# A routed 1x1-convolution layer on one core: half of the high part of x is copied by GpSimd

## Chip, cores and metric

One core of one Trainium2 chip. The metric is the device time of one launch in microseconds (us); the kernel before took 2839.08 us as the median of three runs (2838.49 to 2840.7). All engines below are those of this one core: TensorE (PE, its weight loads PEld), VectorE (DVE), ScalarE (ACT), GpSimd (POOL) and the queue of SyncE (SP), which issues every transfer of x and of the output.

## What is computed

x is 32 images of 256 channels of 80 x 80, float32. The reference, cut to what matters:

```
x_in   = silu(bn1(w1 @ x))                    # 256 -> 128 channels, per pixel
logits = x_in @ router_w.T + router_b         # 4 experts
wd     = the softmax weights of the top 2 experts, divided by their sum
ye     = silu(ebn_e(ew[e, :, :, 1, 1] @ x_in))   # the center tap only, each e of 4
mix    = sum over e of wd[e] * ye[e]
out    = silu(bn3(w3 @ mix)) + x              # 128 -> 256 channels
```

## The kernel before

The 204,800 pixels are cut into 400 chunks of 512. With 256 channels on 128 partitions a chunk of x is two blocks of 512 columns, 1024 in all, side by side in `x_ring`. The batch norms are folded into weights and shifts at the start. To keep float32 precision, every value that goes into a matmul is split into a high part of the type fp32r and a low part, the remainder; a product of two such values is three matmuls (high x high, low weight x high, high weight x low), in `product` (L775 to L782, matmul at L781).

Every engine runs its own step function once per chunk step s, in a fixed order written out by hand, and works on chunks at different distances ahead of or behind s; semaphores hold the engines together. For the part around the change:

- ScalarE's step (L533): silu of expert 0 and of expert 1 (`expert_silu`, L499), silu of output half 0 (`output_silu`, L517, chunk s-2), the high part of the mix (`high_mix`, L509), **the high part of x of chunk s+5** (`high_x`, L444), the copy of the logits (`copy_logits`, L466, even steps only), silu of expert 2, tanh of the gap (`gap_tanh`, L479, odd steps only), silu of output half 1, silu of expert 3, two small gate copies, silu of the tokens (`token_silu`, L450), the high part of the tokens (`high_tokens`, L458), the signs (L472).
- GpSimd's step (L421): two small gate operations (`side_gate`: `part_sum` L380 and `logits` L384 on even steps, `signed_tanh` L389 and `half_more` L395 on odd ones), the residual addition of chunk s-2 (`residual`, L410, 1024 columns, waits for both output silus of that chunk), and **x_lo of chunk s+5** (`split_x`, L402, 1024 columns).
- TensorE's step (L859), 36 matmuls: expert 0, expert 1, output half 0 (chunk s-2), the spread of gate 0 (`spread`, L835), expert 2, the router of chunk s+3 (L804, L806), expert 3, spread 1, output half 1, spread 2, the first convolution of chunk s+4 (`conv`, writes ps_tok, waits for `x_lo_made` at L787), spread 3. Expert e waits until the silu of expert e-2, taken round over the chunks, has emptied its bank of ps_y (L815).
- VectorE's step (L729) multiplies and adds the experts (L699, L706), makes the low parts of tokens and mix (L689, L712), and computes the gates in between; `diff` (L632, even steps) waits for ScalarE's copy of the logits, `gap` (L659) is in odd steps.

The gates are computed for two chunks at once, so that the pattern repeats every two steps. `x_hi` and `x_lo` have two buffers each, by the parity of the chunk; whoever writes `x_hi` waits until the first convolution of two chunks earlier is done.

Of the kernel before, what the change touches and what calls it, by code (L numbers as in the profile page):

```python
# [10 lines left out]
ACT = mybir.ActivationFunctionType  # L11
# [53 lines left out]
def moe_conv_kernel(  # L65
# [28 lines left out]
    KC = C1 // P  # L94
# [18 lines left out]
    with ctx:  # L113
        def sb(name, shape, dt=F32):
            return ctx.enter_context(nc.sbuf_tensor(name, shape, dt))

        def sem(name):
            return ctx.enter_context(nc.semaphore(name))


        x_ring = sb("x_ring", [P, KC, RING * PIECE])
        out_ring = sb("out_ring", [P, CO, RING * PIECE])
        x_hi = sb("x_hi", [P, 2, KC, CHUNK], F32R)
# [81 lines left out]
        w_ready = sem("w_ready")  # L205
        x_loaded = [sem(f"x_loaded{n}") for n in range(RING)]
        out_free = [sem(f"out_free{n}") for n in range(RING)]
        x_hi_made = sem("x_hi_made")
        x_lo_made = sem("x_lo_made")
        conv_done = sem("conv_done")  # L210
        tok_silu = sem("tok_silu")
# [31 lines left out]
        def shifted(i, o, n, by):  # L243
            return i, o + by, None if n is None else n + by

        def exists(n):
            return n is None or 0 <= n < n_chunks

        def has_before(n, least):

            return n is None or n >= least

        def count(i, o, each=1, plus=0):

            return i * (each * PERIOD) + (each * o + plus)

        def pairs(i, o, each=1, plus=0):

            return i * (each * PAIRS) + (each * (o // 2) + plus)

        def made(i, o, name):

            return pairs(i, o, len(GATE_OPS), GATE_AT[name])

        def side_made(i, o, name):

            return pairs(i, o, len(SIDE_OPS), SIDE_AT[name])
# [6 lines left out]
        def rounds(i, o):  # L274

            return i + o // PERIOD

        def pieces_of(o):

            at = o % PERIOD * CHUNK  # L280
            return sorted({at // PIECE, (at + CHUNK - 1) // PIECE})

        def place(o):

            at = o % PERIOD * CHUNK
            return slice(at, at + CHUNK)

        def run_steps(engine, step, lead_in):

            for s in range(-LEAD, 0):  # L290
                lead_in(0, s, s)
            for s in range(n_chunks + LAG):
                step(s // PERIOD, s % PERIOD, s)
# [51 lines left out]
        @block.gpsimd  # L345
        def _(pool):

            nc.gpsimd.memset(ident[:, :], 0.0).then_inc(consts_made, 1)
            nc.gpsimd.memset(select[:, :, :], 1.0).then_inc(consts_made, 1)
            nc.gpsimd.memset(half[:, :], 0.5).then_inc(consts_made, 1)  # L350
            nc.gpsimd.memset(tie[:, :, :], -TINY).then_inc(consts_made, 1)
            nc.gpsimd.memset(gate_parts[:, :, :], 0.0).then_inc(consts_made, 1)
            nc.gpsimd.memset(router_both[:, :].bitcast(F32), 0.0).then_inc(consts_made, 1)
            nc.gpsimd.memset(router_hi[:, :].bitcast(F32), 0.0).then_inc(consts_made, 1)
            pool.wait_ge(consts_made, 7)
            nc.gpsimd.affine_select(out=ident[:, :], in_=ident[:, :], compare_op=ALU.not_equal, fill=1.0, base=0,
                                    pattern=[[-1, P]], channel_multiplier=1).then_inc(consts_made, 1)

            nc.gpsimd.affine_select(out=tie[:, :, :], in_=tie[:, :, :], compare_op=ALU.is_gt, fill=0.0, base=0,
                                    pattern=[[1, E], [-1, E]], channel_multiplier=0).then_inc(consts_made, 1)  # L360

            for_parts = select[:, :, :].rearrange("p (q e) m -> p q e m", q=QUARTERS)
            nc.gpsimd.affine_select(out=for_parts, in_=for_parts, compare_op=ALU.is_ge, fill=0.0, base=0,
                                    pattern=[[-BLOCK, QUARTERS], [-PARTS, E], [0, P]], channel_multiplier=1)\
                .then_inc(consts_made, 1)
            pool.wait_ge(consts_made, 10)
            nc.gpsimd.affine_select(out=for_parts, in_=for_parts, compare_op=ALU.is_ge, fill=0.0, base=PARTS - 1,
                                    pattern=[[BLOCK, QUARTERS], [PARTS, E], [0, P]], channel_multiplier=-1)\
                .then_inc(consts_made, 1)

            def side_gate(i, o, n, turn):


                if not exists(n) or turn >= len(SIDE_TURNS[o % 2]):
                    return
                name = SIDE_TURNS[o % 2][turn]
                if name == "part_sum":

                    pool.wait_ge(gate_step, made(i, o, "turned_logits"))
                    nc.gpsimd.tensor_tensor(part_sum[:, :, :], turned_logits[:, :, 0:E],  # L380
                                            turned_logits[:, :, E:2 * E], ALU.add).then_inc(side_step, 1)
                elif name == "logits":
                    pool.wait_ge(side_step, side_made(i, o, "part_sum"))
                    nc.gpsimd.tensor_tensor(logits[:, :, :], part_sum[:, :, :],  # L384
                                            rb[:, :].unsqueeze(1).broadcast_to(G8), ALU.add).then_inc(side_step, 1)
                elif name == "signed_tanh":
                    pool.wait_ge(sign_made, pairs(i, o, 1, 1))
                    pool.wait_ge(tanh_made, pairs(i, o, 1, 1))
                    nc.gpsimd.tensor_tensor(signed_tanh[:, :, :], half_sign[:, :, :],  # L389
                                            tanh_gap[:, :].unsqueeze(2).broadcast_to(G8), ALU.mult)\  # L390
                        .then_inc(side_step, 1)
                elif name == "half_more":

                    pool.wait_ge(side_step, side_made(i, o, "signed_tanh"))
                    nc.gpsimd.tensor_tensor(half_more[:, :, :], signed_tanh[:, :, :],  # L395
                                            half[:, :].unsqueeze(2).broadcast_to(G8), ALU.add).then_inc(side_step, 1)

            def split_x(i, o, n):

                if exists(n):  # L400
                    pool.wait_ge(x_hi_made, count(i, o, 1, 1))
                    nc.gpsimd.tensor_tensor(x_lo[:, o % 2], x_ring[:, :, place(o)], x_hi[:, o % 2].bitcast(F32),  # L402
                                            ALU.subtract).then_inc(x_lo_made, 1)

            def residual(i, o, n):

                if exists(n):
                    for j in range(CO):
                        pool.wait_ge(out_silu[j], count(i, o, 1, 1))
                    nc.gpsimd.tensor_tensor(out_ring[:, :, place(o)], out_ring[:, :, place(o)],  # L410
                                            x_ring[:, :, place(o)], ALU.add).then_inc(res_added, 1)

            def lead_in(i, o, n):
                def at(by):
                    return shifted(i, o, n, by)

                side_gate(*at(2), 0)
                side_gate(*at(2), 1)
                split_x(*at(5))

            def step(i, o, n):  # L421
                def at(by):
                    return shifted(i, o, n, by)

                side_gate(*at(2), 0)
                side_gate(*at(2), 1)
                residual(*at(-2))
                split_x(*at(5))

            run_steps(pool, step, lead_in)  # L430

        @block.scalar
        def _(act):
# [3 lines left out]
            def high_x(i, o, n):  # L437

                if exists(n):
                    for ring in pieces_of(o):  # L440
                        act.wait_ge(x_loaded[ring], rounds(i, o) * 16 + 16)
                    if has_before(n, 2):
                        act.wait_ge(conv_done, count(i, o - 2, 1, 1))
                    nc.scalar.activation(x_hi[:, o % 2], x_ring[:, :, place(o)], ACT.Copy).then_inc(x_hi_made, 1)  # L444

            def token_silu(i, o, n):

# [455 lines left out]
```

## Time and profile before

| | |
|---|---|
| median of three runs | 2839.08 us (2838.49 to 2840.7) |
| the profiled execution, its own time | 2840.0 us |
| its span in the profile | 2838.3 us |
| mean granted TensorE clock | 0.996 |
| PE busy | 2795.6 us (98%) |
| DVE busy | 2672.6 us (94%) |
| ACT busy | 2621.7 us (92%) |
| POOL busy | 2110.2 us (74%) |
| HBM read, written | 212.36 MB, 209.72 MB |

Busy times are of one profiled execution. A matmul's record overlaps the next one's, so what a matmul costs is the distance from its start to the next start. A start that follows the end of another instruction closely shows either that the engine was not free before, or that a semaphore released it; the timelines below name a releaser where the engine had been idle.

### The profile page before, as it was taken

How to read it: one execution, taken by the hardware profiler on the slowest of the kernel's cores; microseconds unless marked ns; L12 is line 12 of the kernel's file. 1: busy time of each engine (PE TensorE's matmuls, PEld its weight loads, DVE VectorE, ACT ScalarE, POOL GpSimd, SP SyncE). 2: the span in 40 equal slices, each digit the busy share in tenths (PEclk: the TensorE clock that was granted, in tenths of full speed). 3: DMA queues.
4: the chain of work that ended last, by engine and by line, in shares of the span. 5: the costliest groups of instructions: out<-in, count | busy, mean ns of one | idle time of the engine just before them, and what ended most of it. 6: DMA issues, size and time to landing. Idle time of an engine off the chain costs nothing.

```text
span 2838.3 us, 50563 instructions
## 1 busy us (share of the span) xinstructions
PE 2795.6 (98%) x14409; PEld 2064.3 (73%) x14409; DVE 2672.6 (94%) x6036; ACT 2621.7 (92%) x5003; POOL 2110.2 (74%) x1615
## 2 busy tenths in 40 slices
PE   5999999999999999999999999999999999999998
PEld 4777777777777777777777777777777777777775
DVE  5999999999999999999999999999999999999997
ACT  5999999999999999999999999999999999999997
POOL 4777777777777777777777777777777777777775
PEclk9999999999999999999999999999999999999999
DMA  3444444444444444444444444444444444444443
GB/s 112 149 149 155 153 154 151 149 155 153 156 150 149 153 154 156 151 149 153 155 155 152 149 149 149 149 149 149 151 155 154 155 149 149 156 153 155 149 149 112
DMA packets 179227, 425.33 MB, mean 150 GB/s; under 512 B 14213, under 2 KB 14601, under 8 KB 178953
## 3 DMA queue, kind: packets, MB, share of 16 engines
q1 hardware_dynamic: 178952, 422.11, 44.6%
q8 instruction: 119, 1.95, 0.3%
q14 instruction: 156, 1.27, 0.1%
HBM read 212.36 MB, written 209.72 MB: 149 GB/s over the span
## 4 chain that ended last, share of the span: by engine, by line
PE 98%; DVE 1%; issue 0%; ACT 0%; SPq 0%; DMA 0%; POOLq 0%; POOL 0%; DVEq 0%; ACTq 0%
PE ps_y L781 39%; PE ps_out L781 20%; PE ps_tok L781 19%; PE ps_gate L835 13%; PE ps_logits L806 3%; PE ps_logits L804 3%; DVE ps_gate L699 0%; DVE tok_lo L689 0%; DVE mix_lo L712 0%; DVE w_scaled L581 0%; DMA rw_raw<-in_L_conv_router_w_dram 0%; POOLq L113 0%; DVE wT_lo L588 0%; DVE bn_scale L575 0%; DVE ps_gate L706 0%
## 5 line engine op out<-in xcount | busy, mean ns | idle before, releaser
L410 POOL TENSOR_TENSOR out_ring<-out_ring,x_ring 128x1024 f32<-128x1024 f32 x400 | 962.5, 2406 | 326.1 <-ACT out_ring L517 321.5
L499 ACT ACTIVATE y<-ps_y,shift 128x512 f32<-128x512 f32 x1600 | 1058.7, 693 | 1.6 <-PE ps_y L781 0.7
L402 POOL TENSOR_TENSOR x_lo<-x_ring,x_hi 128x1024 fp32r<-128x1024 f32 x400 | 964.9, 2412 | 11.4 <-ACT x_hi L444 11.4
L699 DVE TENSOR_TENSOR ps_gate<-y,ps_gate 128x512 f32<-128x512 f32 x1200 | 826.8, 689 | 80.5 <-PE ps_gate L835 79.6
L781 PE MATMUL ps_y<-tok_hi,wT_hi 128*128 128x512 f32 x1600 | 697.5, 436 | 0.4 <-ACT y L499 0.4
L835 PE MATMUL ps_gate<-gates_T,select 128*128 128x256 bf16 x3200 | 627.3, 278 | 4.0 <-DVE acc L706 3.3
L781 PE MATMUL ps_y<-tok_lo,wT_hi 128*128 128x512 f32 x1600 | 628.8, 393 | 0.0
L781 PE MATMUL ps_y<-tok_hi,wT_lo 128*128 128x512 f32 x1600 | 627.7, 392 | 0.0
L517 ACT ACTIVATE out_ring<-ps_out,shift 128x512 f32<-128x512 f32 x800 | 554.1, 693 | 5.6 <-PE ps_out L781 5.6
L706 DVE TENSOR_TENSOR acc<-ps_gate,acc 128x512 f32<-128x512 f32 x800 | 548.5, 686 | 0.1
L835 PEld LDWEIGHTS ps_gate<-gates_T,select 128*128 128x128 bf16 x3200 | 184.5, 98 | 438.4 <-issue 323.8
L444 ACT ACTIVATE x_hi<-x_ring 128x1024 fp32r<-128x1024 f32 x400 | 428.8, 1072 | 1.7 <-DMA x_ring<-in_x_dram 1.7
L781 PE MATMUL ps_out<-mix_hi,wT_hi 128*128 128x512 f32 x800 | 349.8, 437 | 2.9 <-ACT out_ring L517 1.7
L781 PEld LDWEIGHTS ps_y<-tok_lo,wT_hi 128*128 128x128 f32 x1600 | 300.2, 188 | 68.4
L781 PE MATMUL ps_tok<-x_hi,wT_hi 128*128 128x512 f32 x800 | 347.3, 434 | 0.6 <-DVE router_both L603 0.6
L781 PEld LDWEIGHTS ps_y<-tok_hi,wT_hi 128*128 128x128 f32 x1600 | 303.6, 190 | 25.6 <-ACT y L499 0.7
L781 PEld LDWEIGHTS ps_y<-tok_hi,wT_lo 128*128 128x128 f32 x1600 | 305.6, 191 | 19.0
L781 PE MATMUL ps_out<-mix_lo,wT_hi 128*128 128x512 f32 x800 | 318.1, 398 | 0.0
L781 PE MATMUL ps_tok<-x_hi,wT_lo 128*128 128x512 f32 x800 | 315.2, 394 | 0.0
L781 PE MATMUL ps_tok<-x_lo,wT_hi 128*128 128x512 f32 x800 | 313.9, 392 | 0.0
L781 PE MATMUL ps_out<-mix_hi,wT_lo 128*128 128x512 f32 x800 | 313.8, 392 | 0.0
L450 ACT ACTIVATE ps_tok<-ps_tok,shift 128x512 f32<-128x512 f32 x400 | 264.2, 661 | 37.4 <-PE ps_tok L781 10.7
(75 smaller groups left out, 4252.1 us busy)
## 6 DMA issues: line engine op xcount, KB each, us to landing
x_ring<-in_x_dram SPq DMA_DIRECT2D x320, 640.0 KB, 5.2
out_dram<-out_ring SPq DMA_DIRECT2D x320, 640.0 KB, 3.6
ew_raw<-in_L_conv_ew_dram SPq DMA_DIRECT2D x1, 2304.0 KB, 10.6
w_raw<-in_L_conv_w_dram SPq DMA_DIRECT2D x2, 128.0 KB, 10.8
bn_v<-in_L_conv_bn_v_dram SPq DMA_DIRECT2D x1, 0.5 KB
bn_v<-in_L_conv_ebn_v_dram SPq DMA_DIRECT2D x1, 2.0 KB
bn_v<-in_L_conv_bn_v_dram SPq DMA_DIRECT2D x1, 1.0 KB
bn_g<-in_L_conv_bn_g_dram SPq DMA_DIRECT2D x1, 0.5 KB
```

The source lines that it names most:

```text
L402: nc.gpsimd.tensor_tensor(x_lo[:, o % 2], x_ring[:, :, place(o)], x_hi[:, o % 2].bitcast(F32), ALU.subtract).then_inc(x_lo_made, 1)
L410: nc.gpsimd.tensor_tensor(out_ring[:, :, place(o)], out_ring[:, :, place(o)], x_ring[:, :, place(o)], ALU.add).then_inc(res_added, 1)
L444: nc.scalar.activation(x_hi[:, o % 2], x_ring[:, :, place(o)], ACT.Copy).then_inc(x_hi_made, 1)
L450: nc.scalar.activation(ps_tok[:, :], ps_tok[:, :], ACT.Silu, bias=shift[:, 0:1]).then_inc(tok_silu, 1)
L499: nc.scalar.activation(y[:, e], ps_y[:, e % 2], ACT.Silu, bias=shift[:, 1 + e:2 + e])\
L517: nc.scalar.activation(out_ring[:, j, place(o)], ps_out[:, :], ACT.Silu, bias=shift[:, 1 + E + j:2 + E + j]).then_inc(out_silu[j], 1)
L699: nc.vector.tensor_tensor(where, y[:, e], ps_gate[:, bank(o, e)], ALU.mult).then_inc(mix_step, 1)
L706: nc.vector.tensor_tensor(where, ps_gate[:, bank(o, e)], acc[:, e - 1], ALU.add).then_inc(mix_step, 1)
L781: last = nc.tensor.matmul(where, w, v, start=(t == 0), stop=(t == len(terms) - 1))
L804: nc.tensor.matmul(ps_logits[:, 0:HALF], router_both[:, weights], tok_hi[:, o % TOK_SLOTS, tokens], start=(q == 0), stop=False)
L806: last = nc.tensor.matmul(ps_logits[:, 0:HALF], router_hi[:, weights], tok_lo[:, o % TOK_SLOTS, tokens], start=False, stop=(q == QUARTERS ...
L835: last = nc.tensor.matmul(ps_gate[:, bank(o, e), part * HALF:(part + 1) * HALF], select[:, (o % 2 * 2 + part) * E + e], gates_T[:, o // 2 ...
```

## The change

The high part of x is made by two engines. ScalarE copies only the first block (512 of the 1024 columns). GpSimd copies the second block itself, right before it computes x_lo, after the same waits that ScalarE has (the pieces of x landed, the convolution of two chunks earlier done). The semaphore `x_hi_made` becomes two, one per block, and x_lo waits for both.

```diff
-        x_hi_made = sem("x_hi_made")
+        x_hi_made = [sem(f"x_hi_made{k}") for k in range(KC)]
...
+            def high_x(i, o, n):
+
+                if exists(n):
+                    for ring in pieces_of(o):
+                        pool.wait_ge(x_loaded[ring], rounds(i, o) * 16 + 16)
+                    if has_before(n, 2):
+                        pool.wait_ge(conv_done, count(i, o - 2, 1, 1))
+                    nc.gpsimd.tensor_copy(x_hi[:, o % 2, 1], x_ring[:, 1, place(o)]).then_inc(x_hi_made[1], 1)
+
             def split_x(i, o, n):
 
                 if exists(n):
-                    pool.wait_ge(x_hi_made, count(i, o, 1, 1))
+                    for k in range(KC):
+                        pool.wait_ge(x_hi_made[k], count(i, o, 1, 1))
                     nc.gpsimd.tensor_tensor(x_lo[:, o % 2], x_ring[:, :, place(o)], x_hi[:, o % 2].bitcast(F32),
                                             ALU.subtract).then_inc(x_lo_made, 1)
...
                 side_gate(*at(2), 0)
                 side_gate(*at(2), 1)
+                high_x(*at(5))
                 split_x(*at(5))
...
                 residual(*at(-2))
+                high_x(*at(5))
                 split_x(*at(5))
...
-                    nc.scalar.activation(x_hi[:, o % 2], x_ring[:, :, place(o)], ACT.Copy).then_inc(x_hi_made, 1)
+                    nc.scalar.activation(x_hi[:, o % 2, 0], x_ring[:, 0, place(o)], ACT.Copy).then_inc(x_hi_made[0], 1)
```

## Rows read from the trace of the kernel before

**Rows 1.** The page: the chain that ended last, shares of the span by engine

```profile
PE 98%; DVE 1%; issue 0%; ACT 0%; SPq 0%; DMA 0%; POOLq 0%; POOL 0%; DVEq 0%; ACTq 0%
```

**Rows 2.** Windows: stretch, then busy us (instructions) of each engine, clock, DMA, GB/s

```profile
100.00:1400.00 1300.00, 1300.00 (x6726) 961.59 (x6724) 1241.61 (x2802) 1222.30 (x2335) 981.75 (x749) 1.00 0.46 151
1400.00:2780.00 1380.00, 1380.00 (x7139) 1020.74 (x7138) 1317.95 (x2976) 1297.27 (x2480) 1042.42 (x793) 1.00 0.46 152
```

**Rows 3.** Groups by line: busy us, mean ns of one, idle before and releaser

```profile
L444 ACT ACTIVATE x_hi<-x_ring 128x1024 fp32r<-128x1024 f32 x400 | 428.8, 1072 | 1.7 <-DMA x_ring<-in_x_dram 1.7
L402 POOL TENSOR_TENSOR x_lo<-x_ring,x_hi 128x1024 fp32r<-128x1024 f32 x400 | 964.9, 2412 | 11.4 <-ACT x_hi L444 11.4
```

**Rows 4.** Timeline of POOL, one odd and one even step: start us, us

```profile
1409.19 2.42 POOL L402 TENSOR_TENSOR x_lo<-x_ring,x_hi 128x1024 fp32r<-128x1024 f32 x1
1411.60 0.25 POOL L380 TENSOR_TENSOR part_sum<-turned_logits 128x32 f32<-128x32 f32 x1
1411.93 0.24 POOL L384 TENSOR_TENSOR logits<-part_sum,rb 128x32 f32<-128x32 f32 x1
1413.73 2.41 POOL L410 TENSOR_TENSOR out_ring<-out_ring,x_ring 128x1024 f32<-128x1024 f32 x1 [1.56 <-ACT out_ring L517]
1416.10 2.41 POOL L402 TENSOR_TENSOR x_lo<-x_ring,x_hi 128x1024 fp32r<-128x1024 f32 x1
1420.18 0.24 POOL L389 TENSOR_TENSOR signed_tanh<-half_sign,tanh_gap 128x32 f32<-128x32 f32 x1 [1.67 <-ACT tanh_gap L479]
```

**Rows 5.** Groups by line, POOL in the first 10 us: one-input and no-input operations

```profile
L353 POOL MEMSET router_both<- 128x640 f32 x1 | 0.6, 635 | 0.0
...
L356 POOL TENSOR_SCALAR_AFFINE_SELECT ident<-ident 128x128 f32<-128x128 f32 x1 | 0.3, 292 | 0.2 <-POOL router_hi L354 0.2
L359 POOL TENSOR_SCALAR_AFFINE_SELECT tie<-tie 128x16 f32<-128x16 f32 x1 | 0.2, 215 | 0.0
L348 POOL MEMSET ident<- 128x128 f32 x1 | 0.2, 204 | 0.3 <-POOLq L892 0.3
```

**Rows 6.** Timeline of ACT from the even step's copy of the logits on

```profile
1412.20 0.20 ACT L466 ACTIVATE ps_gating<-logits 128x32 f32<-128x32 f32 x1 [0.27 <-POOL logits L384]
1412.34 0.67 ACT L499 ACTIVATE y<-ps_y,shift 128x512 f32<-128x512 f32 x1
1412.91 0.68 ACT L517 ACTIVATE out_ring<-ps_out,shift 128x512 f32<-128x512 f32 x1
1413.48 0.69 ACT L499 ACTIVATE y<-ps_y,shift 128x512 f32<-128x512 f32 x1
1414.31 0.66 ACT L450 ACTIVATE ps_tok<-ps_tok,shift 128x512 f32<-128x512 f32 x1
1415.00 0.60 ACT L458 ACTIVATE tok_hi<-ps_tok 128x512 fp32r<-128x512 f32 x1
...
1415.57 1.27 ACT L499 ACTIVATE y<-ps_y,shift 128x512 f32<-128x512 f32 x2
```

**Rows 7.** The waits of the whole span: us in total, times, longest us

```profile
ACT ps_gating L466 <- POOL logits L384: 60.9, 192, 8.2
```

**Rows 8.** Timeline of the weight loads: experts 1 and 2, convolution of the odd step

```profile
1414.81 0.19 PEld L781 LDWEIGHTS ps_y<-tok_hi,wT_hi 128*128 128x128 f32 x1
...
1416.55 0.19 PEld L781 LDWEIGHTS ps_y<-tok_hi,wT_hi 128*128 128x128 f32 x1
...
1419.59 0.19 PEld L781 LDWEIGHTS ps_tok<-x_hi,wT_hi 128*128 128x128 f32 x1
```

**Rows 9.** Timelines of DVE and PEld near the start: a wait and its release

```profile
24.00 0.69 DVE L689 TENSOR_TENSOR tok_lo<-ps_tok,tok_hi 128x512 fp32r<-128x512 f32 x1 [4.34 <-ACT tok_hi L458]
...
24.75 0.19 PEld L804 LDWEIGHTS ps_logits<-tok_hi,router_both 128*128 128x128 f32 x1 [2.83 <-DVE tok_lo L689]
```

**Rows 10.** Timeline of DVE: `diff` of the even step, a mul of the odd one

```profile
1412.67 0.29 DVE L632 TENSOR_TENSOR ps_gating<-ps_gating,logits 128x128 f32<-128x128 f32 x1
...
1419.03 0.70 DVE L699 TENSOR_TENSOR ps_gate<-y,ps_gate 128x512 f32<-128x512 f32 x1 [0.40 <-PE ps_gate L835]
```

## The prediction

> **What bounds the kernel now.** I read the page first. PE is busy for 98% of the span and makes 98% of the chain that ended last, with no other engine over 1% [rows 1]. That is a share, so I asked for windows next: in the 2680 us from 100 to 2780 PE is busy every microsecond, at the full granted clock, while POOL is busy for 981.75 of 1300 us and ACT for 1222.30 [rows 2]. TensorE has no hole there. So nothing that another engine does less of can shorten the steady part, and the change can only be free or cost something; it costs as soon as one result reaches TensorE after the moment at which TensorE asks for it. The question is how much slack each such result has now. For that I read the timelines of one pair of steps, since the pattern repeats every two steps. A pair lasts 13.92 us: a step issues 36 matmuls (12 of the experts, 6 of the outputs, 8 of the spreads, 4 of the router, 6 of the convolution), and 6726 of them in 1300 us [rows 2] are 186.8 steps of 6.96 us. In what follows "9.19" stands for 1409.19 us, and so on.
>
> **What ScalarE saves.** Its copy shrinks from 1024 to 512 columns. It takes 1072 ns [rows 3]; the copy of 512 columns to the same type takes 0.60 us [rows 6]. That frees some 0.47 us per step, 188 us over 400 steps. Where does it go? In the even step the next ScalarE instruction in order is the copy of the logits, and it already waits for GpSimd: 0.27 us here, 192 times in the run [rows 6, 7]. Saved time in front of a wait makes the wait longer and nothing else. In the odd step the next waiting instruction is the tanh, which waits for VectorE. I count the saving as nothing.
>
> **What GpSimd gets.** 400 copies of 512 columns, each in front of x_lo, and x_lo has to wait for it. The trace has no such copy. Bounds from rows 5: a memset of 128 columns takes 204 ns and of 640 takes 635 ns, 0.84 ns per column, so 512 columns that are only written would take 0.53 us. An affine select reads one input and writes one output: 215 ns for 16 columns and 292 ns for 128, 0.69 ns per column, 0.56 us for 512; with the memset's 0.84 ns it would be 0.61 us, and I take 0.64 us as the end on that side. From above, the two-input subtraction: 2412 ns for 1024 columns and 250 ns for 32, (2412 - 250) / 992 = 2.18 ns per column [rows 3, 4], so 1.30 us for 512. From below, a line through the origin at 0.84 ns per column is 0.43 us. I take 0.56 us, the affine select's value, the row nearest in kind. That the output is fp32r adds nothing: x_lo is written as fp32r at 2.41 us and the residual as float32 at the same 2.41 us [rows 4].
>
> The Trainium skill, page "GPSIMD Engine Reference", section 3.1, says that a simple body bound by its read and write ports needs 1.03 cycles per element, 0.44 us for 512 at 1.2 GHz as an estimate without a fixed part, and in the same place it reports 769 ns for 512 elements of a real loop; by the first the sum below would be nothing, by the second some 64 us. The rows contain the fixed part, so I go by them.
>
> Independent instructions on GpSimd start 0.04 us before the one ahead has ended (13.73 + 2.41 = 16.14, the next starts at 16.10). A dependent one starts 0.08 us after it (11.60 + 0.25 = 11.85, `logits` at 11.93) [rows 4]. So the copy moves x_lo by 0.56 + 0.08 = 0.64 us. The waits that come with it cost nothing: the convolution of two chunks earlier is over before the residual starts, and the x pieces were already needed by ScalarE's copy, which runs earlier for the same chunk. GpSimd has the room in sum, 1.7 us idle per step; the order is what matters.
>
> **Where it lands: first ring.** In the odd step x_lo ends at 9.19 + 2.42 = 11.61 and `part_sum`, next in the queue, starts at 11.60: back to back [rows 4]. With the copy, `part_sum`, `logits` and ScalarE's copy of the logits (released at 12.20, 0.03 us after `logits` ended) move by 0.61 us. Everything behind it on ScalarE moves too: silu of expert 2, of output half 1 and of expert 3 run at intervals of 0.57 us. Then comes the token silu, which has 0.26 us of play (13.48 + 0.57 = 14.05, it starts at 14.31), tok_hi, the signs and the silu of the next chunk's expert 0 at 15.57 [rows 6]. That one thus moves by 0.61 - 0.26 = 0.35 us and ends at 15.57 + 0.69 + 0.35 = 16.61. TensorE needs it to empty the bank for expert 2, whose weight load starts at 16.55 [rows 8]. A wait ended 0.06 us after the releasing instruction (24.00 + 0.69 = 24.69, load at 24.75) [rows 9]. So the load would start at 16.67, **0.12 us late**. The silu of expert 3 ends at 13.48 + 0.69 + 0.61 = 14.78, plus 0.06 is 14.84 against the load of expert 1 at 14.81 [rows 8]: 0.03 late, contained in the 0.12.
>
> Is it repeated? The odd step of GpSimd begins with a wait for the tanh, 1.67 us [rows 4], which hangs on VectorE's mul that waits for TensorE's spread [rows 10]. So each pair starts again from a point on TensorE, and each pair loses the 0.12. VectorE's `diff` moves from 12.67 to about 13.04 (12.20 + 0.20 + 0.61 + 0.03), 0.37 us, and it has 0.40 us of idle before the mul at 19.03 [rows 10]; it is just covered. Without that cover (a copy over about 0.59 us) the delay would enter the same ring by another way.
>
> **Second ring.** The residual of the even step waits for the silu of output half 1 [rows 4], which has moved by 0.61; its own copy adds 0.64. x_lo ends at 16.10 + 2.41 + 1.25 = 19.76, plus 0.06 is 19.82; the convolution's weight load is at 19.59 [rows 8]: 0.23 us late. This path runs from a point in one odd step to a point after it in the next odd step, and returning to the start takes a second pair, so it costs 0.23 per two pairs, 0.115 per pair. Both rings run at the same time; the period is set by the longer, not by their sum.
>
> **The sum.** 0.12 us per pair of 13.92 us, over the stretch from about 60 to 2780 us, 195 pairs: 23.4 us. In the lead-in ScalarE's shorter copy may give back half a microsecond once; the tail has no copy. 2840.0 + 23 = 2863.4 for the profiled execution's own time (its span 2838.3 plus 1.7). The median of the runs is 0.9 us lower, so I predict 2862.5 us, 0.8% more. With a copy of T us the loss per pair is T - 0.44 by the first ring and about the same by the second: T = 0.43 us gives none, 0.53 gives 17 us (2857), 0.64 gives 39 us (2878), 0.80 gives 70 us (2909), 1.30 gives 168 us (3007).
>
> **The rivals.** (a) **Slack that I do not see, or a shorter copy: no change**, 2839 (2836 to 2844). The loss is a difference of small numbers; a copy of 0.44 us, or 0.1 us of play in one link of ScalarE's chain (its instructions move closer when nothing holds them), takes it away. For it: PE has no hole now, and no result has been late in 2680 us [rows 2]. Against it: both rings, worked out from different rows, come out positive. It decides at a shift of 0.49 us of the logits' copy. The skill's 1.03 cycles per element belong here. (b) **A slow copy**, 0.8 us or more: 2900 to 3007. For it: GpSimd's two-input operations are at 2.18 ns per column. Against it: the memset and the affine select are at 0.84 and 0.69 [rows 5]. VectorE's cover of 0.40 us is then gone and the whole ring, `diff` to gap to tanh to residual to x_lo, is the bound. (c) **Faster**: ScalarE, 92% busy, is what holds TensorE in ways that the profile hides, and 188 us less of it help. The gapless PE of rows 2 excludes it for the steady part; what is left is the lead-in, 1 or 2 us at most, 2838.
>
> **How the numbers follow.** My forecast (a copy of 0.5 to 0.75 us, 2845 to 2900) has 0.62, rival (a) 0.28, (b) 0.07, (c) 0.03. About 0.2%, 5.7 us, is what a measurement of this kernel can tell from no change. Faster by more: 0.03. Within: the 0.28 of (a), 0.28. Slower: 0.62 + 0.07 = 0.69. The range reaches down to (a), at 2838, and up to a copy of 0.75 us, 2840 + 195 x 0.31 = 2900; I cut it at 2895, which leaves out (b), (c) and a sliver of the forecast.
>
> **What would show it.** In the profile after: POOL copies of 512 columns at about 0.56 us; ScalarE's wait for `logits` grown from 0.3 to about 1.4 us (0.47 saved, 0.61 added), some 270 us in total; waits of PE or PEld for y (L499) and for x_lo (L402), which the list now lacks, of about 0.12 us and 0.23 us; a period of some 14.04 us; PE under full busy share in the steady windows. If the copy takes 0.56 us and PE still has no hole, the slack was misjudged; if it takes 0.8 us or more, only the term was. If ScalarE's wait for `logits` grows by the saved 0.47 us alone, the first ring does not exist.

## The result, and the profile after

The changed kernel takes 2888.64 us (2887.89 to 2888.93, four runs) against 2839.55 us before (2838.49 to 2840.7, four runs): 49 us more, ratio 1.0172, interval 1.0155 to 1.019. Forecast were 2862.5 us. The direction and the place were right; the loss is twice what the sum gave.

GpSimd's groups by line, each shape apart, in the changed kernel (x_lo is now L412, the residual L420, the new copy L405):

```profile
L412 POOL TENSOR_TENSOR x_lo<-x_ring,x_hi 128x1024 fp32r<-128x1024 f32 x400 | 963.4, 2409 | 61.8 <-ACT x_hi L456 3.5 <-POOL x_hi L405 0.9
L405 POOL CAST x_hi<-x_ring 128x512 fp32r<-128x512 f32 x400 | 245.6, 614 | 5.9 <-PE ps_tok L793 5.9
```

The copy takes 614 ns, where the sum had 560. Beside it is a second surprise: GpSimd sat idle for 61.8 us in front of x_lo, some 0.14 us each time, and only 4.4 of them have a releaser. The subtraction itself has not become slower (2412 ns before, [rows 3]). GpSimd's timeline of one odd and one even step, the twin of [rows 4]:

```profile
1403.00 2.41 POOL L420 TENSOR_TENSOR out_ring<-out_ring,x_ring 128x1024 f32<-128x1024 f32 x1
1405.35 0.62 POOL L405 CAST x_hi<-x_ring 128x512 fp32r<-128x512 f32 x1
1406.12 2.41 POOL L412 TENSOR_TENSOR x_lo<-x_ring,x_hi 128x1024 fp32r<-128x1024 f32 x1
1408.49 0.25 POOL L380 TENSOR_TENSOR part_sum<-turned_logits 128x32 f32<-128x32 f32 x1
1408.82 0.24 POOL L384 TENSOR_TENSOR logits<-part_sum,rb 128x32 f32<-128x32 f32 x1
1410.63 2.41 POOL L420 TENSOR_TENSOR out_ring<-out_ring,x_ring 128x1024 f32<-128x1024 f32 x1 [1.56 <-ACT out_ring L529]
1412.97 0.63 POOL L405 CAST x_hi<-x_ring 128x512 fp32r<-128x512 f32 x1
1413.74 2.40 POOL L412 TENSOR_TENSOR x_lo<-x_ring,x_hi 128x1024 fp32r<-128x1024 f32 x1
...
1424.76 2.40 POOL L420 TENSOR_TENSOR out_ring<-out_ring,x_ring 128x1024 f32<-128x1024 f32 x1 [1.56 <-ACT out_ring L529]
...
1438.92 2.41 POOL L420 TENSOR_TENSOR out_ring<-out_ring,x_ring 128x1024 f32<-128x1024 f32 x1 [1.56 <-ACT out_ring L529]
```

Read the starts. From the residual to x_lo there are 3.11 us (1410.63 to 1413.74), and there were 2.37 (1413.73 to 1416.10, [rows 4]): x_lo is 0.74 us late by this copy. `part_sum` follows x_lo's start after 2.37 us instead of 2.41, so the logits are late by 0.71 (1403.00 to 1406.12 is 3.12, 0.75 more than 2.37, less 0.04). From one even residual to the next there are 14.13 and 14.16 us; a pair of steps took 13.92. That is 0.225 us per pair, 44 us over 195 pairs. The waits of the whole span (us in total, times, longest):

```profile
ACT ps_gating L478 <- POOL logits L384: 267.3, 200, 8.1
...
PEld ps_tok L793 <- POOL x_lo L412: 41.9, 193, 0.5
...
PEld ps_y L793 <- ACT y L511: 7.3, 31, 0.7
```

ScalarE's wait for the logits grew from 60.9 us [rows 7] to 267.3, with the shorter copy in front of it and the logits themselves later: the saved work turned into waiting. TensorE's weight loads now wait for x_lo in nearly every pair (193 times), 0.22 us each, and the loads of the experts for the silu y 31 times only. Now the windows, against [rows 2]:

```profile
100.00:1400.00 1300.00, 1299.79 (x6611) 944.11 (x6610) 1230.16 (x2755) 1117.60 (x2296) 1071.77 (x918) 1.00 0.45 149
1400.00:2800.00 1400.00, 1399.56 (x7117) 1016.19 (x7116) 1324.58 (x2965) 1202.53 (x2470) 1153.68 (x989) 1.00 0.45 149
```

PE still looks busy for 1299.79 of 1300 us, but it did 6611 matmuls in them instead of 6726, 1.7% fewer at the same granted clock. The stall hides under the records, as TensorE's matmuls and then its loads show at one such place:

```profile
1415.87 0.39 PE L847 MATMUL ps_gate<-gates_T,select 128*128 128x256 bf16 x2
1416.19 0.50 PE L793 MATMUL ps_tok<-x_hi,wT_hi 128*128 128x512 f32 x1
```

```profile
1415.86 0.12 PEld L847 LDWEIGHTS ps_gate<-gates_T,select 128*128 128x128 bf16 x2 [0.28 <-issue]
1416.19 0.19 PEld L793 LDWEIGHTS ps_tok<-x_hi,wT_hi 128*128 128x128 f32 x1 [0.21 <-POOL x_lo L412]
```

The matmul ahead ends at 1416.26 by its record and the next starts at 1416.19, so no idle is counted; only the weight load shows the 0.21 us.

### The profile page after: what moved, and what is told of

It reads as the page before. It is cut to its first block, busy times and chain, and to the rows that moved or that the text cites. A ratio compares the mean times of both kernels' runs of the same rounds, so it can differ in the third digit from the quotient of the medians.

```text
span 2886.8 us, 51762 instructions
## 1 busy us (share of the span) xinstructions
PE 2843.9 (99%) x14409; PEld 2062.4 (71%) x14409; DVE 2694.6 (93%) x6036; ACT 2439.5 (85%) x5003; POOL 2343.4 (81%) x2015
## 4 chain that ended last, share of the span: by engine, by line
PE 96%; DVE 1%; POOL 1%; issue 0%; ACT 0%; SPq 0%; POOLq 0%; DMA 0%; DVEq 0%; ACTq 0%
PE ps_y L793 38%; PE ps_tok L793 20%; PE ps_out L793 19%; PE ps_gate L847 13%; PE ps_logits L816 3%; PE ps_logits L818 3%; POOL x_lo L412 0%; POOL out_ring L420 0%; DVE ps_gate L711 0%; ACT out_ring L529 0%; POOL x_hi L405 0%; DVE tok_lo L701 0%; DVE mix_lo L724 0%; DMA rw_raw<-in_L_conv_router_w_dram 0%; POOLq L113 0%
## 5 line engine op out<-in xcount | busy, mean ns | idle before, releaser
L420 POOL TENSOR_TENSOR out_ring<-out_ring,x_ring 128x1024 f32<-128x1024 f32 x400 | 962.2, 2405 | 325.2 <-ACT out_ring L529 255.0
L412 POOL TENSOR_TENSOR x_lo<-x_ring,x_hi 128x1024 fp32r<-128x1024 f32 x400 | 963.4, 2409 | 61.8 <-ACT x_hi L456 3.5
L724 DVE TENSOR_TENSOR mix_lo<-ps_gate,mix_hi 128x512 fp32r<-128x512 f32 x400 | 269.0, 673 | 14.8 <-ACT mix_hi L521 1.3
```

What stands on the lines that cost most here:

```text
L724: nc.vector.tensor_tensor(mix_lo[:, o % 2], ps_gate[:, bank(o, E - 1)], mix_hi[:, o % 2].bitcast(F32), ALU.subtract).then_inc(mix_lo_made, 1)
```

## The experiments

My theory after the result: the loss comes from the order alone. A ring is here a chain of results, each waiting for the one before, that comes back one or two pairs of steps later to the engine where it began; what it lacks in slack lengthens the period. A copy on GpSimd's way makes x_lo late by C and, in odd steps, the logits late by D. Two rings close: the first, through ScalarE's chain to expert 2, costs D - 0.49 per pair; the second, through x_lo of the next even step, costs (D + C - 1.02) / 2. The constants are those of the prediction (0.26 and 0.23 of play in the first; a load at 19.59 against 18.51 + 0.06 in the second). The rivals were that the added work or its use of memory costs, that ScalarE's saving matters, and that one of the rings does not exist. All edits are to the changed kernel. The kernel before, run again beside each group of experiments, had medians from 2839.77 to 2840.81 us.

**Is it the place or the work?** The same copy at the points where GpSimd waits anyway:

```diff
+                if o % 2 == 1:
+                    high_x(*at(5))
                 side_gate(*at(2), 0)
                 side_gate(*at(2), 1)
+                if o % 2 == 0:
+                    high_x(*at(5))
                 residual(*at(-2))
-                high_x(*at(5))
                 split_x(*at(5))
```

> GpSimd makes the same copy, but at the points where it waits anyway: in even steps ahead of the residual, in odd steps ahead of the tanh operations. Order theory (the loss is the 0.77 us by which x_lo, and behind it the logits, are late): no loss, 2837 to 2842 us. Work theory (GpSimd's added 246 us of copying, or the copy's use of memory beside the other engines, is what costs): the loss stays, 2880 to 2890 us.

Measured: 2840.57 us, ratio 1.0002 (0.9993 to 1.001). GpSimd's timeline:

```profile
1405.08 0.61 POOL L405 CAST x_hi<-x_ring 128x512 fp32r<-128x512 f32 x1
1406.79 0.24 POOL L389 TENSOR_TENSOR signed_tanh<-half_sign,tanh_gap 128x32 f32<-128x32 f32 x1 [1.10 <-ACT tanh_gap L494]
...
1412.65 0.61 POOL L405 CAST x_hi<-x_ring 128x512 fp32r<-128x512 f32 x1
1414.27 2.41 POOL L420 TENSOR_TENSOR out_ring<-out_ring,x_ring 128x1024 f32<-128x1024 f32 x1 [1.01 <-ACT out_ring L532]
```

All 400 copies are there, at 616 ns each, and free. The waits of 1.67 and 1.56 us [rows 4] have become 1.10 and 1.01. The whole loss was the place, not the work.

**Out of the way in odd steps alone**, in front of x_lo in even steps:

```diff
+                if o % 2 == 1:
+                    high_x(*at(5))
                 side_gate(*at(2), 0)
...
                 residual(*at(-2))
-                high_x(*at(5))
+                if o % 2 == 0:
+                    high_x(*at(5))
                 split_x(*at(5))
```

> The copy is out of the way in odd steps, and in front of x_lo as in the change in even steps. Both rings start with the logits that the odd step's copy delays. Theory of the rings: no loss, x_lo of the even step only 0.77 us later against a slack of 1.02 us, 2838 to 2842 us. Rival (x_lo in front of the convolution is late by itself, with no part of the logits): a wait of the convolution's weight load for x_lo in every pair and some 2860 to 2889 us.

Measured: 2840.85 us, ratio 1.0002 (0.9993 to 1.0011). A copy right in front of the convolution's x_lo costs nothing as long as the logits are on time.

**Out of the way in even steps alone**, in front of x_lo in odd steps:

```diff
                 side_gate(*at(2), 1)
+                if o % 2 == 0:
+                    high_x(*at(5))
                 residual(*at(-2))
-                high_x(*at(5))
+                if o % 2 == 1:
+                    high_x(*at(5))
                 split_x(*at(5))
```

> The copy is out of the way in even steps, and in front of x_lo as in the change in odd steps. The logits are 0.74 us late, x_lo of the even step as well, within its slack of 1.02 us, so the second ring does not bind and the first stands alone. If the first ring binds by 0.74 - 0.49 = 0.25 us a pair: 2885 to 2889 us, with waits of expert 2's weight load for y. If ScalarE's chain has more play than the rows say, and only the second ring made the loss: 2839 to 2860 us.

Measured: 2882.23 us, ratio 1.0149 (1.0133 to 1.0164): 42.1 us, 0.216 per pair. That is 2.8 us under the lower end of what was expected, which took 0.74 for D; D - 0.49 is 0.22 with the 0.71 measured above. The waits, then the weight loads of experts 1 and 2:

```profile
PEld ps_y L796 <- ACT y L514: 77.8, 391, 0.7
```

```profile
1408.17 0.19 PEld L796 LDWEIGHTS ps_y<-tok_hi,wT_hi 128*128 128x128 f32 x1 [0.15 <-ACT y L514]
...
1410.01 0.19 PEld L796 LDWEIGHTS ps_y<-tok_hi,wT_hi 128*128 128x128 f32 x1 [0.23 <-ACT y L514]
```

Two waits for y in each pair, at the two loads that the prediction names, and none for x_lo in steady state. Together they are 77.8 us where the kernel lost 42.1, so the waits of the loads name the path but do not add up to the loss. So the first ring exists and is worth most of the loss by itself.

**Do both rings exist, and does the second close over two pairs?** A second copy of the same 512 columns, into a tile that nobody reads, in the even steps alone, then in the odd ones alone (`o` is here the number of the chunk, five ahead of the step, so that 1 is an even step):

```diff
+        x_spare = sb("x_spare", [P, 2, CHUNK], F32R)
...
+                    if o % 2 == 1:     # 0 in the other kernel
+                        nc.gpsimd.tensor_copy(x_spare[:, o % 2], x_ring[:, 1, place(o)])
                     nc.gpsimd.tensor_copy(x_hi[:, o % 2, 1], x_ring[:, 1, place(o)]).then_inc(x_hi_made[1], 1)
```

> A second copy, into a tile that nobody reads, in even steps alone. The logits stay 0.72 us late (odd step), x_lo of the even step is another 1.29 us later. First ring 0.72 - 0.49 = 0.23 us a pair. Second ring: 0.72 + 1.29 - 1.02 = 0.99 us late. If that ring closes only over two pairs, it costs half, 0.5 us a pair: 2935 to 2945 us. If it closes in each pair: 1.0 us a pair, 3025 to 3040 us. If only the first ring counts: 2882 to 2890 us.

> The same second copy in odd steps alone. The logits are 1.26 us late. First ring 1.26 - 0.49 = 0.77 us a pair, closed in each pair: 2988 to 2998 us. If only the second ring counts, 1.26 + 0.74 - 1.02 = 0.98 us over two pairs: 2933 to 2945 us, as in the even steps.

Measured: 2940.9 us, ratio 1.0354 (1.0336 to 1.0371), with the second copy in even steps; 2994.95 us, ratio 1.0543 (1.0527 to 1.0559), with it in odd steps. Against the kernel before that is 0.51 and 0.79 us per pair; over the change, the same second copy adds 0.26 us in the even step and 0.54 in the odd one. In the first of the two kernels the convolution's weight load waits like this, in three pairs running:

```profile
1384.25 0.19 PEld L796 LDWEIGHTS ps_tok<-x_hi,wT_hi 128*128 128x128 f32 x1 [0.73 <-POOL x_lo L415]
...
1398.43 0.19 PEld L796 LDWEIGHTS ps_tok<-x_hi,wT_hi 128*128 128x128 f32 x1 [0.29 <-POOL x_lo L415]
...
1413.56 0.19 PEld L796 LDWEIGHTS ps_tok<-x_hi,wT_hi 128*128 128x128 f32 x1 [0.75 <-POOL x_lo L415]
```

Long, short, long: a ring of two pairs (between the last two the loads of experts 1 and 2 waited for y as well). What is late by 1 us in sum is paid once in two pairs.

**How steep is it, and where does it begin?** Two copies in every step (the line with `x_spare` above, without the condition), and a copy of only 256 columns, with ScalarE copying the other 768:

```diff
-                    nc.gpsimd.tensor_copy(x_hi[:, o % 2, 1], x_ring[:, 1, place(o)]).then_inc(x_hi_made[1], 1)
+                    nc.gpsimd.tensor_copy(x_hi[:, o % 2, 1, HALF:CHUNK], x_ring[:, 1, last_part(o)[0]])\
+                        .then_inc(x_hi_made[1], 1)
...
-                    nc.scalar.activation(x_hi[:, o % 2, 0], x_ring[:, 0, place(o)], ACT.Copy).then_inc(x_hi_made[0], 1)
+                    nc.scalar.activation(x_hi[:, o % 2, 0], x_ring[:, 0, place(o)], ACT.Copy)
+                    nc.scalar.activation(x_hi[:, o % 2, 1, 0:HALF], x_ring[:, 1, last_part(o)[1]], ACT.Copy)\
+                        .then_inc(x_hi_made[0], 1)
```

> GpSimd copies the 512 columns twice, once into a tile that nobody reads. Ring theory: shift 0.77 + 0.58 = 1.35 us, logits 1.32 late, loss 0.83 us a pair by either ring, 2995 to 3006 us. If GpSimd's idle time (1.4 us a step in the changed kernel) takes the second copy: 2888 to 2900 us.

> GpSimd copies 256 columns instead of 512, ScalarE the other 768 in two instructions. By the sum: copy 0.39 us plus gap 0.14, less 0.04 of overlap, shift 0.50, the logits 0.48 us late, just under the threshold of 0.49: 2838 to 2846 us. If the loss is proportional to the copy, with no threshold: half of the 49 us, 2861 to 2866 us.

Measured: 2999.24 us, ratio 1.0562 (1.0547 to 1.0578); and 2846.65 us, ratio 1.0024 (1.0014 to 1.0033), 0.65 us over the upper end of what was expected. Half the copy costs 7 us, not 24: there is a threshold, and 256 columns stand just at it. GpSimd's group and the waits of that kernel:

```profile
L410 POOL CAST x_hi<-x_ring 128x256 fp32r<-128x256 f32 x400 | 160.7, 402 | 5.7 <-PE ps_tok L801 5.7
```

```profile
PEld ps_y L801 <- ACT y L519: 6.5, 29, 0.7
```

There TensorE waits for y in single pairs, about as often as in the changed kernel (29 and 31 times), and hardly for x_lo. With the slack used up, small irregularities that were covered before reach TensorE. What starts each of them was not settled.

**The gap ahead of x_lo.** Two waits stand there, on ScalarE's half and on the copy. One of them moved ahead of the copy:

```diff
+                    pool.wait_ge(x_hi_made[0], count(i, o, 1, 1))
                     nc.gpsimd.tensor_copy(x_hi[:, o % 2, 1], x_ring[:, 1, place(o)]).then_inc(x_hi_made[1], 1)
...
-                    for k in range(KC):
-                        pool.wait_ge(x_hi_made[k], count(i, o, 1, 1))
+                    pool.wait_ge(x_hi_made[1], count(i, o, 1, 1))
```

> The wait for ScalarE's half is put ahead of GpSimd's copy, so that only the wait for its own copy stands between copy and x_lo. If the two waits in a row are what makes the gap of 0.14 us where a single one made 0.08: gap 0.08, shift 0.71 instead of 0.77, 2874 to 2880 us. If not: gap 0.14 and 2887 to 2890 us.

Measured: 2873.17 us, ratio 1.0116 (1.0103 to 1.013), 0.8 us under the lower end. GpSimd's timeline:

```profile
1417.59 2.41 POOL L420 TENSOR_TENSOR out_ring<-out_ring,x_ring 128x1024 f32<-128x1024 f32 x1 [1.56 <-ACT out_ring L529]
1419.95 0.61 POOL L406 CAST x_hi<-x_ring 128x512 fp32r<-128x512 f32 x1
1420.64 2.41 POOL L412 TENSOR_TENSOR x_lo<-x_ring,x_hi 128x1024 fp32r<-128x1024 f32 x1
```

The copy ends at 1420.56 and x_lo starts at 1420.64, 0.08 us later as between `part_sum` and `logits` [rows 4]; in the changed kernel it is 0.14 (1412.97 + 0.63 to 1413.74). The first wait had long been met by ScalarE, and still it cost 0.07 us between two dependent instructions and 15 us in the end, two copies of it per pair.

**ScalarE's part alone, and GpSimd's part alone.** In one kernel ScalarE copies its 512 columns and nobody the others (x_hi is zeroed once; the high part of the second block is left out):

```diff
-                high_x(*at(5))     # GpSimd's, in its step and its lead-in
...
+            nc.gpsimd.memset(x_hi[:, :, :, :].bitcast(F32), 0.0).then_inc(x_hi_made[1], 1)
```

> Only ScalarE's part of the change: it copies 512 columns, and nobody copies the other half, which stays zero (that part of the high x, and with it the split of the second block, is left out). If ScalarE's saved 0.41 us a step is worth nothing: 2837 to 2842 us. If it is worth something, and is hidden in the change by a larger loss: under 2834 us.

In the other ScalarE copies all 1024 columns as before, and GpSimd's copy goes to a tile that nobody reads:

```diff
-                    nc.gpsimd.tensor_copy(x_hi[:, o % 2, 1], x_ring[:, 1, place(o)]).then_inc(x_hi_made[1], 1)
+                    nc.gpsimd.tensor_copy(x_spare[:, o % 2], x_ring[:, 1, place(o)]).then_inc(x_hi_made[1], 1)
...
-                    nc.scalar.activation(x_hi[:, o % 2, 0], x_ring[:, 0, place(o)], ACT.Copy).then_inc(x_hi_made[0], 1)
+                    nc.scalar.activation(x_hi[:, o % 2], x_ring[:, :, place(o)], ACT.Copy).then_inc(x_hi_made[0], 1)
```

> Only GpSimd's part of the change: its copy goes to a tile that nobody reads, ScalarE still copies all 1024 columns. If GpSimd's order alone makes the loss: within 3 us of the change with the gap as it is, 2884 to 2892 us. If ScalarE's saving had softened it: over 2900 us.

Measured: 2841.05 us, ratio 1.0003 (0.9994 to 1.0013), and 2889.08 us, ratio 1.0174 (1.0159 to 1.0189). ScalarE's saving is worth nothing, neither before nor in the changed kernel, and GpSimd's copy explains the loss alone. ScalarE's two waits show where the saving went, first with its full copy (the second of these kernels), then in the changed kernel:

```profile
ACT ps_gating L479 <- POOL logits L385: 182.7, 199, 7.9
ACT tanh_gap L492 <- DVE gap L672: 23.2, 125, 1.1
```

```profile
ACT ps_gating L478 <- POOL logits L384: 267.3, 200, 8.1
ACT tanh_gap L491 <- DVE gap L671: 117.9, 200, 1.1
```

The waits grow by 84.6 us in the even steps and by 94.7 in the odd ones, 179 us in all, where ScalarE's busy time is 170 us lower (2610.0 and 2439.5).

The runs beside the formula, per pair over 195 pairs; C and D are read from starts on GpSimd as above (of the two kernels with a second copy in one kind of step, from the kernels with one and with two):

| kernel | C even | D odd | first ring | second ring | measured |
|---|---|---|---|---|---|
| 256 columns | 0.53 | 0.50 | 0.01 | 0.00 | 0.04 |
| one wait ahead | 0.67 | 0.64 | 0.15 | 0.15 | 0.17 |
| copy exposed in odd steps | 0 | 0.71 | 0.22 | none | 0.22 |
| the change | 0.74 | 0.71 | 0.22 | 0.22 | 0.25 |
| two copies in even steps | 1.30 | 0.71 | 0.22 | 0.50 | 0.51 |
| two copies in odd steps | 0.74 | 1.26 | 0.77 | 0.49 | 0.79 |
| two copies | 1.30 | 1.26 | 0.77 | 0.77 | 0.82 |

The larger ring gives the measured value each time, within 0.05 us. In the last row these two rings are not the whole account. With two copies in every step GpSimd does not wait for the tanh any more (5 times in the run, against 198 in the changed kernel), as its timeline shows:

```profile
1409.38 2.39 POOL L414 TENSOR_TENSOR x_lo<-x_ring,x_hi 128x1024 fp32r<-128x1024 f32 x1
1411.72 0.25 POOL L390 TENSOR_TENSOR signed_tanh<-half_sign,tanh_gap 128x32 f32<-128x32 f32 x1
...
1412.25 2.41 POOL L422 TENSOR_TENSOR out_ring<-out_ring,x_ring 128x1024 f32<-128x1024 f32 x1
```

The pair then no longer starts again from TensorE. A third ring has closed in each pair on GpSimd and ScalarE alone: logits, silu of output half 1, even residual, x_lo, odd residual, x_lo, logits. Of its slack, 1.67 us was the wait for the tanh [rows 4], 0.05 the overlap of 1411.77 and 1411.72, and 0.06 the shorter way from `signed_tanh` to the residual (0.52 us for 0.58, medians of the two runs); so it costs C + D - 1.78 = 0.78 us, beside 0.77 for the other two. No run tells the three apart in that kernel. In the other rows this sum stays under the larger of the two; with two copies in even steps the wait for the tanh is missing in about every second pair (101 waits), and what that does to the alternation was not settled.

No version beats both kernels: TensorE has no hole before the change, and the best ones (the copy out of the way) only equal it.

## Why the prediction was right or wrong

**What bounds the kernel**: right. Nothing that ScalarE saved came through (2841.05 us with its part alone).

**ScalarE's saving**: right in effect, off in size: 0.47 us a step was forecast from a copy that reads the matmul banks; from x_ring the 512 columns take 0.66 us, and busy time fell by 182 us instead of 188. It turned into waiting, for the logits in even steps and for the gap in odd ones. That the wait for the logits came out at 267.3 us where some 270 were forecast is partly luck: the forecast added 0.47 saved and 0.61 of lateness, the runs show 0.41 and 0.71, and the two errors nearly cancel.

**The copy's term: this is the step that failed.** The sum had 0.56 + 0.08 = 0.64 us per copy; measured are 0.61 + 0.14 or 0.15, some 0.76 from the copy's start to that of x_lo. Two parts. The duration: I took the affine select's 0.69 ns per column, the nearest in kind, though its two rows are 16 and 128 columns wide and the slope was carried to 512. The copies give 402 ns for 256 and 614 ns for 512, 0.83 ns per column and 0.19 us fixed, which is the memset's 0.84 ns from rows reaching to 640 columns. The value with that slope stood in the text, as 0.61, and was passed over. The gap: I took the 0.08 us of an instruction behind one wait, while the change puts two waits there; it measured 0.14 to 0.15, and with one of them moved 0.08. With the true term the working on record gives 0.76 - 0.44 = 0.32 less 0.08 for the gap already in the 0.44, that is 0.24 us a pair, 47 us, against 49 measured. The loss is a difference of nearly equal numbers, 0.64 less 0.52, so that 0.12 more in the term doubled it.

**Both rings, their play and the factor of one half**: right, each shown by a run of its own. The threshold, 0.49 us for the logits, is where the 256 columns put it, to 0.03 us.

**VectorE's cover**: wrong, without effect on the sum. It was to be gone with a copy over 0.59 us. The copy took 0.61 and the logits are 0.71 us late, and still the mul waits for TensorE's spread in most pairs, 0.17 us each:

```profile
DVE ps_gating L644 <- ACT ps_gating L478: 37.6, 188, 0.9
DVE ps_gate L711 <- PE ps_gate L847: 28.6, 171, 1.0
```

My reading, which no run isolates: from one such spread to the next TensorE itself moves back by at least D - 0.49, so against TensorE `diff` is never later than 12.20 + 0.49 + 0.20 + 0.03 - 12.67 = 0.25 us, which leaves 0.15 of the 0.40. With D at 1.26 (two copies in odd steps) the same wait is still there, 170 times at 0.17 us.

**That the waits would show for y and for x_lo, 0.12 and 0.23 us**: half. The x_lo wait is there, 0.22 us, 193 times; the wait for y shows only 31 times, as each pair's pause at the convolution already moves TensorE's whole order back by what y lacks. Where x_lo's is taken away (the copy exposed in odd steps alone) the waits for y appear, 391 of them. So the list of waits names one of two rings of equal length.

**PE under full busy share**: wrong as a sign. PE was at 1299.79 of 1300 us; the count of matmuls fell instead.

**The rivals**: no change (0.28) fell, as the slack was no larger than the rows said. A copy of 0.8 us or more (0.07) fell too, at 0.61; so did a faster kernel (0.03), since neither ScalarE's part alone nor any other version gained. One figure of the forecast does not follow its own formula: a copy of 0.5 us gives 2851 us, not the 2845 of its lower end. The page "GPSIMD Engine Reference" of the Trainium skill, section 3.1, gives 1.03 cycles per element for a simple body: the slope here agrees (0.83 ns is 0.99 cycles at 1.2 GHz), but without the fixed 0.19 us it would have forecast no loss. Its 769 ns for 512 elements of a real loop are over the 614 ns measured here.

## What to carry to other kernels

Where one engine has no hole and the others have room, ask not how much room an engine has but at which places of its order: the same copy cost 49 us in front of x_lo and nothing where GpSimd waited anyway. Follow a delay around the ring until it returns to the engine that bounds, and count over how many periods it returns. A loss near a threshold is a difference, so price its term from the widest rows of the trace, and count the waits in front of an instruction as well as the instruction; and on TensorE count matmuls, or read the weight loads' waits, since a busy share can hide a stall of 1.7%.

## What the runs showed of the hardware that was not expected

A wait that has long been met is not free on GpSimd in front of a dependent instruction: 0.14 us from the end of the copy to the start of x_lo with two waits, 0.08 us with one. In front of an instruction that does not depend on the one ahead, met waits showed no cost: the copy, behind its own waits, starts 0.06 us before the residual's end (1403.00 + 2.41 to 1405.35). And work added in series with a slack used up does not only move the period: in the kernel with 256 columns single pairs lost some tenths of a microsecond (29 waits for y) where the kernel before had one such wait in the whole run.
